# Last attention unit: sums inverted token by token, projection and layer norm started ahead, expert weights loaded early

### Which function is being tuned?

```python
qkv = (x @ w_qkv.T).reshape(B, N, 3, H, D).transpose(2, 0, 3, 1, 4)
...
attn = jnp.einsum('bhnd,bhmd->bhnm', q * scale, k).astype(jnp.float32)
attn = jax.nn.softmax(attn, axis=-1).astype(dtype)
out = jnp.einsum('bhnm,bhmd->bhnd', attn, v)
out = out.transpose(0, 2, 1, 3).reshape(B, N, C)
return out @ w_proj.T + b_proj
...
router_logits = x_flat @ gate_w
router_probs = jax.nn.softmax(router_logits, axis=-1)
expert_idx = jnp.argmax(router_probs, axis=-1)
...
    h = jax.nn.gelu(x_flat @ w1[e] + b1[e], approximate=False)
    y = h @ w2[e] + b2[e]
...
x = x + jnp.tanh(g_xattn[0]) * _L0_xattn_ref(_layernorm(x, axis=-1), ctx_2048, L0_xattn_w_qkv, L0_xattn_w_proj, L0_xattn_b_proj)
x = x + jnp.tanh(g_ffn[0]) * _L0_ffn_ref(_layernorm(x, axis=-1), L0_ffn_gate_w, L0_ffn_w1, L0_ffn_b1, L0_ffn_w2, L0_ffn_b2)
```

### What was edited?

The last unit's bank is copied by ScalarE in four pieces. Each piece is the stationary operand of a small product with four columns of the selection matrix, which puts the sums of 128 tokens on partitions (four columns each); VectorE inverts the 16 columns, spreads them, and TensorE turns them back with a product against the identity, which VectorE uses as the factor from PSUM. The second half's projection is split: three head groups of each block are issued ahead of the sums, and the fourth after them; the first half's is issued one head group a step. The layer norm, transposition and router of the first half of the tokens move ahead of the second half's residual, with epsilon as a bias of the square root; ten filler products are gone. Half the expert weights are read when the seventh unit begins and the rest when the last scores are made. In the router one VectorE instruction takes the place of two; in the feed-forward some waits of TensorE are dropped or put together.

```diff
 STEPS_ALL = max(max(POLY_VALUES_AT), max(LUT_VALUES_AT)) + 1
-PROJECT_AT = {LUT_FIRST[UNITS - 1] + 89 + 4 * t: t for t in range(TT // 2)}
+PROJECT_AT = {LUT_FIRST[UNITS - 1] + 88 + i: (i // GROUPS, i % GROUPS) for i in range(TT // 2 * GROUPS)}
...
                     for b in range(SLOT_BLOCKS):
                         sp.dma_start(slot_rows[b * P:(b + 1) * P, :], blank[:, :]).then_inc(blank_out, 16)

+            def load_experts(e0, e1, loaded):
+
+                for e in range(e0, e1):
+                    sp.dma_start(w_all[:, e, 0:FF], w1[e]).then_inc(loaded, 16)
+                    sp.dma_start(w_all[:, e, FF:2 * FF].rearrange("p (f c) -> p f c", f=FFC),
+                                 w2[e].rearrange("(f p) c -> p f c", p=P)).then_inc(loaded, 16)
+                    sp.dma_start(w_all[:, e, 2 * FF:W_COLS], b2[e:e + 1, :].broadcast_to([P, C])).then_inc(loaded, 16)
+
+            sp.wait_ge(scores_ready, LUT_FIRST[UNITS - 2])
+            load_experts(0, EARLY_EXPERTS, w_all_in)
+            sp.wait_ge(scores_ready, LUT_ALL)
+            load_experts(EARLY_EXPERTS, EXPERTS, w_all_in)
+
             sp.wait_ge(flag_done, 1)
             redo = sp.value_load(lflag[0:1, 0:1], min_val=0, max_val=1)
             with sp.If(redo > 0):
...
                         sp.wait_ge(scores_ready, LUT_ALL + LUT_FIRST[2 * (g - 1)])
                     load_group(2 * GROUPS + g, g)
                 sp.wait_ge(owner_done, 2)
-
-            for e in range(EXPERTS):
-                sp.dma_start(w_all[:, e, 0:FF], w1[e]).then_inc(w_all_in, 16)
-                sp.dma_start(w_all[:, e, FF:2 * FF].rearrange("p (f c) -> p f c", f=FFC),
-                             w2[e].rearrange("(f p) c -> p f c", p=P)).then_inc(w_all_in, 16)
-                sp.dma_start(w_all[:, e, 2 * FF:W_COLS], b2[e:e + 1, :].broadcast_to([P, C])).then_inc(w_all_in, 16)
+                load_experts(0, EXPERTS, w_again_in)

             sp.wait_ge(rows_out, 16 * TT)
             for i in range(SETS):
...
+            nc.gpsimd.iota(iota8[:, :, :], pattern=[[0, TT], [1, EXPERTS]], base=-EXPERTS, channel_multiplier=0,
                            allow_small_or_imprecise_dtypes=True).then_inc(pool_step, 1)
...
+                pe.wait_ge(o_copied, (UNITS - 1) * base + u + 1)
                 pe.wait_ge(taken, 2 * (poly0 + sum(step < LUT_FIRST[u + 1] + SUMS_AT for step in POLY_STEP)))
                 nc.tensor.matmul(O[:, 1, :], selL[:, :], Uraw[:, u % 2, :], start=True, stop=True).then_inc(l_ready, 1)

+            def turn_rows(half):
+
+                for t in range(4 * half, 4 * half + 4):
+                    pe.wait_ge(x2n_done, TT * base + t + 1)
+                    last = nc.tensor.transpose(S[:, half, (t % 4) * P:(t % 4 + 1) * P] if half == 0 else O[:, 0, (t % 4) * P:(t % 4 + 1) * P],
+                                               xrow[:, t, 0:C], ident[:, :])
+                last.then_inc(transposed2, 1)
+
+            def router_logits(half):
+
+                pe.wait_ge(evacuated2, 2 * base + half + 1)
+                for t in range(4 * half, 4 * half + 4):
+                    last = nc.tensor.matmul(S[:, 5, t * EXPERTS:(t + 1) * EXPERTS], xT[:, t * P:(t + 1) * P], gw_sb[:, :],
+                                            start=True, stop=True)
+                if half:
+                    last.then_inc(logits_ready, 1)
+
             pe.wait_ge(o_zero, 1 + base)
-            def project(t):
-
-                if t == 0:
+
+            def project(t, g):
+
+                if t == 0 and g == 0:
                     pe.wait_ge(normed, (UNITS - 1) * (base + 1))
                     pe.wait_ge(taken, 2 * POLY_ALL * (base + 1))
                     pe.wait_ge(wps_in, 16 * GH)
-                if t >= TT // 2:
-                    pe.wait_ge(last_normed, 4 * base + t - TT // 2 + 1)
-                for g in range(GROUPS):
-                    last = nc.tensor.matmul(attended(t // 4)[:, t % 4, :], U[:, g, t * P:(t + 1) * P], wps[:, g, :],
-                                            start=(g == 0), stop=(g == GROUPS - 1))
-                if t % 4 == 3:
+                last = nc.tensor.matmul(attended(t // 4)[:, t % 4, :], U[:, g, t * P:(t + 1) * P], wps[:, g, :],
+                                        start=(t % 4 == 0 and g == 0), stop=(t % 4 == 3 and g == GROUPS - 1))
+                if t % 4 == 3 and g == GROUPS - 1:
                     last.then_inc(proj_done, 1)
+
+            def project_early(t):
+
+                if t == TT // 2:
+                    pe.wait_ge(exp_done, lut0 + max(a for a in range(LUT_ALL) if (lut0 + a) % S_SLOTS == 1) + 1)
+                for g in range(EARLY_G):
+                    project(t, g)
+
+            def gather_sums(i):
+
+                pe.wait_ge(last_copied, 4 * base + i + 1)
+                if i == 0:
+                    pe.wait_ge(exp_done, lut0 + LUT_ALL)
+                last = nc.tensor.matmul(S[:, 1, i * GH:(i + 1) * GH], Uraw[:, 1, i * P:(i + 1) * P], selL[:, ::32],
+                                        start=True, stop=True)
+                if i == 3:
+                    last.then_inc(sums_turned, 1)
+
+            def spread_inverse(i):
+
+                pe.wait_ge(inverse_rows, 4 * base + i + 1)
+                if i == 3:
+                    pe.wait_ge(x1_done, 2 * base + 1)
+                nc.tensor.matmul(inverse_bank(i), linv[:, 1, i * P:(i + 1) * P], ident[:, :],
+                                 start=True, stop=True).then_inc(inverse_spread, 1)

             for step in range(STEPS_ALL):
                 if step < LUT_ALL:
...
                 if step - SUMS_AT in LUT_FIRST[1:UNITS]:
                     spread_sums(LUT_FIRST.index(step - SUMS_AT) - 1)
                 if step in PROJECT_AT:
-                    project(PROJECT_AT[step])
-            pe.wait_ge(x1_done, 2 * base + 1)
-            spread_sums(UNITS - 1)
-            for t in range(TT // 2, TT):
-                project(t)
+                    project(*PROJECT_AT[step])
+                if step == LUT_ALL:
+                    project_early(TT // 2)
+            project_early(TT // 2 + 1)
+            for i in range(4):
+                gather_sums(i)
+            project_early(TT // 2 + 2)
+            project_early(TT // 2 + 3)
+            for i in range(4):
+                spread_inverse(i)
+            turn_rows(0)
+            for i in range(4):
+                pe.wait_ge(last_normed, 4 * base + i + 1)
+                project(TT // 2 + i, GROUPS - 1)
+            router_logits(0)
+            turn_rows(1)
+            router_logits(1)

         def route_pe(pe, base):
-
-            for i in range(WARM_TAIL):
-                nc.tensor.matmul(S[:, 5, 0:P], ident[:, :], ident[:, :], start=True, stop=True)
-            for t in range(TT):
-                pe.wait_ge(x2n_done, TT * base + t + 1)
-                last = nc.tensor.transpose(S[:, t // 4, (t % 4) * P:(t % 4 + 1) * P], xrow[:, t, 0:C], ident[:, :])
-                if t % 4 == 3:
-                    last.then_inc(transposed2, 1)
-            for t in range(TT):
-                if t % 4 == 0:
-                    pe.wait_ge(evacuated2, 2 * base + t // 4 + 1)
-                last = nc.tensor.matmul(S[:, 5, t * EXPERTS:(t + 1) * EXPERTS], xT[:, t * P:(t + 1) * P], gw_sb[:, :],
-                                        start=True, stop=True)
-            last.then_inc(logits_ready, 1)

             pe.wait_ge(moe_consts, 6)
             pe.wait_ge(ones_done, 1)
...
                 last = nc.tensor.matmul(S[:, 3, 0:EXPERTS], ones_sq[:, :], flat[:, t * EXPERTS:(t + 1) * EXPERTS],
                                         start=(t == 0), stop=(t == TT - 1))
             last.then_inc(rank_ready, 1)
+
+        def inverse_bank(i):
+            return (S[:, 2, 0:P], S[:, 4, 0:P], S[:, 5, 0:P], O[:, 1, 0:P])[i]

         def attended(half):
...
                 last.then_inc(xg_turned, 1)

             def up(b):
-                pe.wait_ge(xgT_done, b // SET + 1)
+                if b % SET == 0:
+                    pe.wait_ge(xgT_done, b // SET + 1)
                 pe.wait_ge(w_ready, 2 * (b + 1))
-                if b >= 2:
-                    pe.wait_ge(gelu_done, FFC * (b - 1))
                 for f in range(FFC):
                     last = nc.tensor.matmul(S[:, b % 2, f * P:(f + 1) * P], w_now[:, b % W_RING, f * P:(f + 1) * P],
                                             xgT[:, b // SET % 2, b % SET * P:(b % SET + 1) * P], start=True, stop=True)
             def down(b):
                 if b >= 2:
                     pe.wait_ge(y_done, b - 1)
+                if b < SLOT_BLOCKS - 1:
+                    pe.wait_ge(gelu_done, FFC * (b + 1))
                 for f in range(FFC):
-                    pe.wait_ge(gelu_done, FFC * b + f + 1)
+                    if b == SLOT_BLOCKS - 1:
+                        pe.wait_ge(gelu_done, FFC * b + f + 1)
```

(159 more changed lines are left out.)

### What did one profiled run look like?

One profiled execution on the slowest core, in us unless ns is written; L12 is line 12 of the kernel. 1 busy time (PEld: TensorE's weight loads), 2 busy tenths in 40 slices (PEclk: granted clock), 3 DMA queues, 4 the chain that ended last, 5 costly groups with the idle time before them and its releaser, 6 DMA issues.

```text
span 910.2 us, 16545 instructions
## 1 busy us (share of the span) xinstructions
PE 849.7 (93%) x6220; PEld 211.9 (23%) x6220; DVE 779.1 (86%) x988; ACT 819.9 (90%) x946; POOL 92.8 (10%) x126
## 2 busy tenths in 40 slices
PE   5399999999999999999999999999999999998587
PEld 4222211111111111111111111111111111124376
DVE  7559889899989998999899998999899989983355
ACT  5299999999999999999999999999999999994234
POOL 2244184000000000000000000000000000000335
PEclk9599999999999999999999999999999999999699
DMA  6564235500153000000440000000000000000830
GB/s 191 170 198 140 66 66 91 146 4 1 24 67 41 1 1 1 2 1 1 55 63 13 1 1 1 2 1 1 2 1 1 2 1 1 2 1 1 251 100 18
DMA packets 39126, 39.33 MB, mean 43 GB/s; under 512 B 5033, under 2 KB 34763, under 8 KB 38466
## 3 DMA queue, kind: packets, MB, share of 16 engines
q1 hardware_dynamic: 37890, 36.24, 17.1%
q0 software_dynamic: 864, 1.59, 0.5%
q10 hardware_dynamic: 288, 0.39, 0.1%
HBM read 27.53 MB, written 10.77 MB: 42 GB/s over the span
## 4 chain that ended last, share of the span: by engine, by line
PE 76%; ACT 12%; issue 4%; SPq 3%; DVE 2%; DMA 1%; POOL 1%; ACTq 1%; POOLq 0%; DVEq 0%
PE O L808 40%; PE S L751 25%; ACT work L1055 12%; PE O L751 4%; PE S L1021 2%; PE S L1030 1%; SPq L463 1%; PE O L855 1%; POOL slot_rows L713 1%; PE S L977 1%; PE S L867 1%; DMA k_parts<-work 0%; PE O L867 0%; ACTq L432 0%; PE O L731 0%
## 5 line engine op out<-in xcount | busy, mean ns | idle before, releaser
L1055 ACT ACTIVATE work<-S 128x1024 f32<-128x1024 f32 x844 | 776.9, 1106 | 11.3 <-PE S L751 9.8
L808 PE MATMUL O<-work,vres 128*9 128x512 f32 x3432 | 456.1, 595 | 0.0
L751 PE MATMUL S<-qst,kst 51*128 51x512 bf16 x1672 | 306.0, 385 | 13.5 <-ACT work L1055 0.5
L751 PEld LDWEIGHTS S<-qst,kst 51*128 51x128 bf16 x1672 | 73.9, 93 | 476.2 <-ACT work L1055 471.8
L1215 DVE TENSOR_SCALAR scratch<-O 128x512 int32<-128x512 f32 x138 | 95.0, 688 | 29.1 <-PE O L751 25.8
L1247 DVE SCALAR_TENSOR_TENSOR scratch<-scratch 128x1024 f32<-128x1024 f32 x92 | 112.3, 1221 | 0.0
L1242 DVE SCALAR_TENSOR_TENSOR scratch<-scratch 128x1024 f32<-128x1024 f32 x92 | 112.3, 1221 | 0.0
L1237 DVE SCALAR_TENSOR_TENSOR scratch<-scratch 128x1024 f32<-128x1024 f32 x92 | 112.1, 1219 | 0.0
L1253 DVE SCALAR_TENSOR_TENSOR scratch<-scratch 128x1024 f32<-128x1024 f32 x69 | 84.0, 1217 | 0.0
L808 PEld LDWEIGHTS O<-work,vres 128*9 128x9 f32 x3432 | 53.8, 88 | 117.8 <-issue 87.9
L696 POOL PARTITION_ALL_REDUCE lall<-lneg x1 | 0.4, 380 | 691.6 <-DVE lneg L1464 691.6
(11 more groups left out here) (189 smaller groups left out, 418.0 us busy)
## 6 DMA issues: line engine op xcount, KB each, us to landing
kst<-k_parts SPq DMA_DIRECT2D x36, 236.0 KB
k_parts<-work SPq DMA_DIRECT2D x14, 384.0 KB, 4.4
kst<-in_L_ffn_w_dram SPq DMA_DIRECT2D x16, 256.0 KB, 5.0
kst<-in_ctx_dram SPq DMA_DIRECT2D x5, 640.0 KB, 7.4
work<-in_ctx_dram SPq DMA_DIRECT2D x6, 512.0 KB, 5.7
kst<-k_parts SPq DMA_DIRECT2D x72, 32.0 KB
slot_rows<-blank SPq DMA_DIRECT2D x15, 129.0 KB, 6.6
work<-slot_rows SPq DMA_DIRECT2D x5, 387.0 KB, 6.2
```

The costliest lines, as they stand in the source:

```text
L751: return nc.tensor.matmul(S[:, bank, :] if bank < S_SLOTS * TAKE else O[:, 1, :], kst[r, 2 * (g % 2) + j // 2, t * P:(t + 1) * P], qst[r, ...
L808: return nc.tensor.matmul(O[32 * j:32 * j + D + 1, 0, :], v, p, start=start, stop=stop, tile_position=(0, 32 * j))
L1055: nc.scalar.activation(probs[:, p0:p0 + count, :], S[:, s0:s0 + count, :], ACT.Exp).then_inc(exp_done, 1)
```

### How long did it take before?

| | us |
|---|---|
| time before, median of 3 runs | 910.94 (910.13 to 912.48) |
| time of the profiled execution | 912.04 |
| span of the profiled execution | 910.2 |
| TensorE busy in the span | 849.7 (93%) |
| ScalarE busy in the span | 819.9 (90%) |
| VectorE busy in the span | 779.1 (86%) |

### Did it help?

Run time stayed within half a per cent, down by 0.29%.

The changed kernel takes 909.56 us (median of 20 runs, 907.62 to 912.53), the kernel before 912.07 us over 20 runs beside it. The ratio is 0.9971, 95% interval 0.9961 to 0.9981: faster by 0.29%, or 2.65 us of 912, about half of the 5.4 us that were forecast. The span of the profiled execution fell from 910.2 to 906.8 us.

What follows compares the result with a forecast made beforehand. The prediction took one serial chain, from last values to sorted store, as the bound; gains of 2.1, 1.6, 0.3, 1 and 0.4 us sum to 5.4 us, giving 905.5 us, range 901.5 to 908.8.

Steps and rivals of the forecast that it cites:

- The forecast's premise: Where the change acts, the kernel is one serial chain that nothing overlaps, so what leaves it leaves the time.
- Projection sooner: Second half's projection, after attention's last values: TensorE works in the gap, projection ends near 838.6 us, gain about 2.1 us.
- Half the layer norm and router off the chain: Behind the projection: half the eight layer-norm multiplications (2.14 us) and sixteen router passes (2.56 us) leave; 1.6 us counted.
- One router instruction in place of two: Router: the merged instruction gains 0.3 us.
- Store free of the weights: Sorted store at the chain's end: without the weights' traffic it gains only 1 us, as they did not hold the end alone.
- Feed-forward: Feed-forward behind the store: fewer waits gain 0.4 us.
- The rival, a stall moved onto the chain: Weights loaded at the scores' end move TensorE's 7.13 us "issue" stall onto the chain: 914.1 us; no chance of its own given.

### Why was the forecast wrong?

The forecast named the right direction and a gain of 5.4 us; 2.65 us were measured (ratio 0.9971). The main cause of the small gain: the change brings the expert rows 4.7 us sooner to the feed-forward, and the feed-forward gives 1.7 us back, 1.28 of it at its start, where TensorE runs at half its clock because its filler products (products whose results nobody reads, issued to keep its clock up) now end 5.6 us before the rows come. With five more fillers, and nothing else altered, the stretch from the issue of the row loads to the first finished block took 7.89 us in place of 10.37. The forecast's premise, that what leaves the serial chain leaves the time, failed there. The traces are compared from the end of the last exponential to the last block: 75.64 us before and 72.69 us after. The difference of 2.95 us agrees with the measured ratio and its interval (0.9961 to 0.9981, 1.7 to 3.6 us).

1. **Projection sooner, forecast 2.1 us: right mechanism, mis-sized, 2.88 us.** From the last exponential to the second half's residual the kernel took 11.14 us before and 8.26 after. Six passes of the projection, issued ahead of attention's last values, cost 0.87 us, as counted (0.8). The price of the others was put between 0.136 and 0.175 us a pass; they ran at 0.11 to 0.12. TensorE was busy all the time from 826 to 837.4 us and its granted clock was 1.00, where before it stood partly idle from 831.1 to 835.1 us and its clock was 0.59 in the second half of the projection.

2. **Half the layer norm and router off the chain, forecast 1.6 us: mis-sized, 0.91 us.** The eight router passes that are left were priced at 0.16 us, the price before, and took 1.89 us, 0.24 each. The change took out ten fillers of this stretch; TensorE stood idle for 2.4 us ahead of the second half's transpositions, and the granted clock was 0.50 from 840.6 to 850.4 us. Nine fillers put into that gap kept the clock at 1.00 up to the passes and brought the passes to 1.06 us and the stretch from the residual to the logits from 6.99 to 6.03 us.

3. **One router instruction in place of two, forecast 0.3 us: right, 0.22 us.** From the logits to the first issue of the sorted store it took 5.11 us before and 4.89 after.

4. **Store free of the weights, forecast 1 us: mis-sized, 0.68 us.** From the first store issue to the row loads it took 13.05 us before and 12.37 after. The early weights let VectorE copy the first blocks' weights while GpSimd issued the store, and two issues took 1.22 and 1.31 us in place of 0.96; with those copies held back until the store had landed the stretch was 11.71 us, 1.34 less than before. The forecast also argued that the weights did not hold the end alone, so that little hung on them. With the chain shorter, much does. With the weights alone read late again, the reading took 24.1 us, the store landed 5.52 us behind its last issue in place of 2.56, the same stretch took 14.73 us, and the kernel's ratio was 0.9986 (interval 0.9972 to 0.9999): about half of the measured gain was gone, and by the traces 2.43 of the 2.95 us.

5. **Feed-forward, forecast 0.4 us faster by fewer waits: failed, 1.74 us slower.** No gain from the dropped waits shows in the time: with them put back alone the ratio was 0.9973, and the blocks behind the first took 29.73 us against 29.81. What the forecast left out is that the fillers hold TensorE's clock until the rows arrive, and that the change moved the two apart. TensorE waits for "issue" (nothing that the profile shows) ahead of the fillers: 7.13 us in the kernel before, while the weights moved, 3.85 us after the change, and 6.72 us again with the weights alone read late. So the fillers began 7.7 us sooner and took 9.02 us in place of 10.02, while the rows came 5.0 us sooner, and the gap between them grew from 1.95 to 5.6 us. In the window of the feed-forward's first 32 passes the granted clock was 0.71 before, 0.56 after and 1.00 with five more fillers. The Trainium skill, "TensorE: Matmul & The Clock Gate", section "What's actually happening", says that the throttled clock is the default and that activity releases it; the trace agrees, with 0.50 at the first passes behind the idle 5.6 us and 1.00 behind fillers that ran up to 0.7 us before the rows.

6. **The rival, a stall moved onto the chain (914.1 us), did not come.** While the second half of the weights was read, from 828.4 us on, TensorE never waited longer than 0.9 us for "issue" before the logits.

With the 13 fillers, the nine fillers in the router and the copies held back, all at once, the stretch was 68.98 us and the ratio 0.9914 (interval 0.9894 to 0.9934; 906.23 us). Up to the row loads that is 6.42 us less than before, where the forecast counted 5.0; so the chain gave what it had been counted for, and the losses at the three places are shown. The three gave 4.05 us one by one and 3.71 together, since the 13 fillers then end some 0.4 us after the rows have come. Not settled is why the blocks behind the first take 0.46 us longer (29.81 us against 29.35 in the one trace before): the altered waits of TensorE explain 0.08 us of it, and 0.37 us falls on one step, from the fifth finished block to the sixth (2.49 us against 2.12), of which no run here shows the cause.

### What carries over to other kernels?

Filler products are tied to a moment: whoever makes a chain shorter must move them too, so that they end when the data arrive (too few left a gap of 5.6 us here, and too many made the first pass wait 0.4 us), and in a serial tail passes should be priced at the clock that a trace shows behind a like idle time. A transfer that lands together with the chain's end should be priced against the shortened chain: here the weights, read late under it, put off the store's landing from 2.56 to 5.52 us behind its last issue. Work that an earlier transfer sets free will run at once, so look at what else is running then, above all at GpSimd's DMA issues under VectorE's copies.

### What did the runs show of the hardware?

An indirect store's issue on GpSimd took 0.96 us alone. Where VectorE copied 128x1152 f32 from SBUF to SBUF at the same time, two issues took 1.11 to 1.60 us in each of the four kernels that were traced so; in the other four, the kernel before among them, the copies came later and all but the first took 0.96 (the first of the eight took 1.31 us in each kernel). Each slow issue began under a copy, and it was longer by 0.15 to 0.64 us where 0.25 to 0.59 us of that copy were left; issues that only ended under a copy, by 0.26 to 0.38 us, still took 0.96. The Trainium skill, "SBUF — State Buffer", section "🔬 SBUF: two separate sides", says that while VectorE runs such a copy in a two-port mode GpSimd is kept from the port pair that the two share and can't write the descriptors of its DMAs. These traces agree as far as they go: the issues that began under the copies were slow, and with the copies moved behind the store they were not. Which mode the copies ran in they do not show.
